# A fused GNN and GRU layer on eight cores: bias product, distances, PSUM banks and gate order rearranged

## What was changed

- The bias of the messages: the bias goes in as two rows of a zeroed 128x128 tile. GpSimd makes from it an f32r tile whose first row is the high part and whose second row is the rest, and TensorE multiplies it with a full f32r tile of ones. Before, it was a product over one partition in f32.
- The warm-up is 8 products, 2 more once the first statistics are done, the bias products, 2 more once the first rstd is done; none between the transposes.
- The distances come behind filter group 1 on TensorE, the factors for them behind pair_cd on VectorE; banks are dealt out anew, so that group 1 has banks 2 and 3.
- The reset gate and the candidate are worked in halves of 512, the update gate comes last in pieces of 512, 256, 256. The end is (z' - 1) * (n - h) and res + h, where before half_h was made and multiplied by z'.
- half_h and GpSimd's part in the end are gone.

```diff
-WARM_UP, WARM_MORE, WARM_FILL = 8, 2, 3
+WARM_UP, WARM_STATS, WARM_RSTD = 8, 2, 2
...
-        brow = sb("brow", [1, P])
+
+        brow, brow_hi, brow_low_row = sb("brow", [P, P]), sb("brow_hi", [P, P], f32r), sb("brow_low_row", [P, P])
+        brow_parts, ones_r = sb("brow_parts", [P, P], f32r), sb("ones_r", [P, P], f32r)
+        p_own, p_sum = sb("p_own", [P, QB]), sb("p_sum", [P, 2 * QB])
...
         B_TRANS, B_CONV1, B_MSG, B_SE, B_WARM = (0, 1), (2, 3), (4, 5), 6, 7
         B_GN = (4, 5)
-        B_OWN, B_PAIR = (1, 4, 1), (0, 5, 0)
-        B_DIST, B_AGG = (2, 3, 6, 7), (2, 3)
-        B_R, B_Z, B_IN = (6, 5, 6), (7, 1, 7), (4, 0, 2)
+        B_OWN, B_PAIR = (1, 2, 1), (0, 3, 0)
+        B_DIST, B_AGG = (6, 7, 4, 5), (6, 7)
+        B_R, B_IN, B_Z = (4, 5), (2, 0), (3, 1, 7)
 
...
+            pool.wait_ge(s_row, 16)
+            pool.tensor_scalar(brow_hi[:], brow[:], 1.0, 0.0, ALU.mult, ALU.add).then_inc(brow_hi_done, 1)
+            pool.wait_ge(ident_set, 1)
+            pool.wait_ge(brow_hi_done, 1)
+            pool.tensor_scalar(brow_low_row[:], brow_hi[:].bitcast(f32), ident[:, 1:2], 0.0, ALU.mult, ALU.add)\
+                .then_inc(brow_low_done, 1)
+            pool.wait_ge(brow_low_done, 1)
+            pool.tensor_tensor(brow_parts[:], brow[:], brow_low_row[:], ALU.subtract).then_inc(bias_set, 1)
             pool.wait_ge(rows_done, 1)
...
-            pool.wait_ge(h_done, 2)
-            for k in range(2):
-                pool.tensor_scalar(slots(half_h[:, halves(k)]), by_slot(h[:, halves(k)]), 0.5, 0.0, ALU.mult, ALU.add)\
-                    .then_inc(half_done, 1)
-
-            at = PIECES[0]
-            pool.wait_ge(half_done, 2)
-            pool.wait_ge(rh_done, 2)
-            pool.wait_ge(tz_act, 1)
-            pool.tensor_tensor(half_h[:, at], tz[:, at], half_h[:, at], ALU.mult).then_inc(zh_first, 1)
-            pool.wait_ge(zh_first, 1)
-            pool.tensor_tensor(res[:, at], res[:, at], half_h[:, at], ALU.add).then_inc(zr_first, 1)
...
-            act.dma_start(brow[:], bias_row).then_inc(s_row, 16)
+            act.wait_ge(brow_zero, 1)
+            act.dma_start(brow[0:2], bias_rows).then_inc(s_row, 16)
...
+            messages_evac(0)
+            act.wait_ge(s_wg, 16)
+            act.activation(wg_hi[:, HID], wg_raw[:, HID], ACT.Copy).then_inc(wg_hi_done, 1)
+            messages_evac(1)
...
             act.wait_ge(twice_rows_done, 1)
             act.wait_ge(base_f_done, 2)
-            act.activation(s_lin[:, 0], bank[B_SE][:, 0:N_NODE], ACT.Identity, bias=base_f[:, 0:1], scale=rows[:, 0:1])\
-                .then_inc(lin_act, 1)
-            act.activation(s_lin[:, 1], bank[B_SE][:, 0:N_NODE], ACT.Identity, bias=base_f[:, 1:2], scale=twice_rows[:, 0:1])\
-                .then_inc(lin_act, 1)
-            act.wait_ge(s_wg, 16)
-            act.activation(wg_hi[:, HID], wg_raw[:, HID], ACT.Copy).then_inc(wg_hi_done, 1)
-            for q in range(2):
-                act.wait_ge(ms_mm, q + 1)
-                act.activation(msg[:, half_tiles(q)], message_lot(q), ACT.Relu).then_inc(ms_act, 1)
+            space_line(0)
             act.wait_ge(ab_done, 1)
             act.activation(xa_hi[:, 0], dif_ab[:, 1, :, 0:UC], ACT.Copy).then_inc(xa_hi_done, 1)
+            space_line(1)
+            act.wait_ge(s02_done, 1)
+            act.activation(wa_hi[:, 0:4], w2_sum[:, S02], ACT.Copy).then_inc(wa_hi_done, 1)
...
+            aggregate_hi(0)
+            aggregate_hi(1)
             content_hi(2)
             reset_tanh(0)
-            update_tanh(0)
+            reset_tanh(1)
             cand_tanh(0)
-            reset_tanh(1)
-            update_tanh(1)
             cand_tanh(1)
-            reset_tanh(2)
-            update_tanh(2)
-            cand_tanh(2)
+            for q in range(len(PIECES)):
+                update_tanh(q)
...
+            def change(c):
+                at = halves(1 - c)
+                dve.wait_ge(cand_done, c + 1)
+                dve.tensor_tensor(slots(cand[:, at]), slots(cand[:, at]), by_slot(h[:, at]), ALU.subtract).then_inc(e_done, 1)
 
             def kept(q):
                 at = PIECES[q]
                 dve.wait_ge(tz_act, q + 1)
-                dve.wait_ge(cand_done, q + 1)
+                dve.wait_ge(e_done, min(q, 1) + 1)
                 dve.scalar_tensor_tensor(cand[:, at], tz[:, at], 1.0, cand[:, at], ALU.subtract, ALU.mult).then_inc(nk_done, 1)
 
             def update(q):
                 at = PIECES[q]
-                if q == 0:
-                    dve.wait_ge(zr_first, 1)
-                else:
-                    dve.wait_ge(zr_done, q)
+                dve.wait_ge(rh_done, 2)
                 dve.wait_ge(nk_done, q + 1)
                 dve.scalar_tensor_tensor(final[:, at], cand[:, at], -0.5, res[:, at], ALU.mult, ALU.add).then_inc(y_done, 1)
...
             dve.memset(ones[:], 1.0).then_inc(ones_set, 1)
+            dve.memset(brow[:], 0.0).then_inc(brow_zero, 1)
...
+            dve.wait_ge(ones_set, 1)
+            dve.tensor_copy(ones_r[:], ones[:]).then_inc(ones_r_set, 1)
...
             h_hi_part(0)
+            h_lo_part(0)
             h_hi_part(1)
-            h_lo_part(0)
...
+            dve.wait_ge(minus_rows_done, 1)
+            dve.wait_ge(sq_act, 1)
+            for k, row in ((0, 2), (1, 1)):
+                dve.wait_ge(lin_act, k + 1)
+                dve.scalar_tensor_tensor(factor[:, k], s_sq[:], minus_rows[:, row:row + 1], s_lin[:, k], ALU.mult, ALU.add)\
+                    .then_inc(factor_done, 1)
...
+            def residual(k):
+                dve.wait_ge(s_res, 16)
+                dve.tensor_tensor(slots(res[:, halves(k)]), slots(res[:, halves(k)]), by_slot(h[:, halves(k)]), ALU.add)\
+                    .then_inc(rh_done, 1)
+
+            dve.wait_ge(pair_mm, 1)
+            dve.wait_ge(own_act, 1)
+            dve.scalar_tensor_tensor(two(p_sum[:]), two(bank[B_PAIR[0]][:]), scale_c[:, 1:2], twice(p_own[:]),
+                                     ALU.mult, ALU.add).then_inc(ps_done, 1)
             dve.wait_ge(s_mask, 16)
             for b in range(CORE_B):
                 affinity(b)
+            base_sum(1)
             own_sum(1)
...
+            aggregate_lo(0)
+            base_sum(2)
+            aggregate_lo(1)
             own_sum(2)
             pair_sum(2)
-            for k in range(2):
-                dve.wait_ge(agh_done, k + 1)
-                dve.tensor_tensor(by_batch(agg_lo[:], k), in_bank(bank[B_AGG[k]][:]), by_batch(agg_hi[:], k).bitcast(f32),
-                                  ALU.subtract).then_inc(agl_done, 1)
             content_lo(2)
-            dve.wait_ge(half_done, 2)
-            dve.wait_ge(s_res, 16)
-            for k in (1, 0):
-                dve.tensor_tensor(res[:, halves(k)], res[:, halves(k)], half_h[:, halves(k)], ALU.add).then_inc(rh_done, 1)
+            residual(1)
             reset(0)
+            residual(0)
+            reset(1)
             candidate(0)
-            reset(1)
-            kept(0)
             candidate(1)
-            update(0)
-            carry(1)
-            carry_sum(1)
-            reset(2)
-            kept(1)
-            update(1)
-            carry(2)
-            carry_sum(2)
-            candidate(2)
-            kept(2)
-            update(2)
+            change(0)
+            change(1)
+            for q in range(len(PIECES)):
+                kept(q)
+                update(q)
 
...
-            def message_bias(q):
-                pe.matmul(message_lot(q), ones[0:1, :], brow[:].unsqueeze(1).to_broadcast([1, HALF_TILES, P]),
-                          start=True, stop=False)
...
             pe.wait_ge(ones_set, 1)
             warm(WARM_UP)
-            pe.wait_ge(s_row, 16)
+            pe.wait_ge(st_done, 2)
+            warm(WARM_STATS)
+            pe.wait_ge(ones_r_set, 1)
+            pe.wait_ge(bias_set, 1)
             for q in range(2):
-                message_bias(q)
-            warm(WARM_MORE)
+                pe.matmul(message_lot(q), ones_r[:], brow_parts[:].unsqueeze(1).to_broadcast([P, HALF_TILES, P]),
+                          start=True, stop=False)
+            pe.wait_ge(rstd_done, 1)
+            warm(WARM_RSTD)
             pe.wait_ge(ident_set, 1)
-            transpose_x(0, 2, 0)
-            warm(WARM_FILL)
-            transpose_x(1, 1, 1)
+            transpose_x(0, 2)
+            transpose_x(1, 1)
...
-            pe.wait_ge(factor_done, 2)
-            pe.wait_ge(lin_act, 2)
-            pe.wait_ge(c1_act, 2)
-            distances()
...
-            pe.wait_ge(gn_act, 1)
             filter_part(own_out(1), wa, xa, [(t if t < 4 else 12, 0, t) for t in range(5)]).then_inc(own_mm, 1)
-            pe.wait_ge(gn_act, 2)
             filter_part(pair_out(1, 0), wa, xa, [(4 + 2 * t, 1, t) for t in range(5)])
             filter_part(pair_out(1, 1), wa, xa, [(5 + 2 * t, 2, t) for t in range(4)]).then_inc(pair_mm, 1)
 
-            pe.wait_ge(own_act, 1)
```

(149 more changed lines are left out.)

2 lines of the change are left out of this document (removed).

## The computation

```python
h = relu(layernorm(x))                       # [32, 256, 128]
# conv branch
c = relu(bn1(conv1(h)))                      # kernel size 1
x_conv = relu(bn2(conv2(c)) + h)             # 17 taps
# message branch
s = h @ w_se.T + b_se                        # 3 features
dist = |s_n|^2 + |s_m|^2 - 2 s_n.s_m
A = exp(-dist) * adj
msg = relu(h @ w_msg.T + b_msg)
x_nmp = A @ msg
# GRU cell
gi = [x_conv, x_nmp] @ w_ih.T + b_ih
gh = h @ w_hh.T + b_hh
r, z = sigmoid(gi_r + gh_r), sigmoid(gi_z + gh_z)
n = tanh(gi_n + r * gh_n)
out = x + (1 - z) * n + z * h
```

## The kernel as it stood

| | |
|---|---|
| time, median of 3 (range) | 60.59 us (60.4 to 61.47) |
| the profiled execution's own time | 60.31 us |
| its span on the slowest core (core 2) | 58.5 us |
| spans of the eight cores | 54.9 to 58.5 us |
| busy: PE, VectorE, ScalarE, GpSimd | 50.2, 41.4, 25.4, 9.1 us |
| share of the chain that ended last | PE 78%, DVE 8%, ACT 5%, issue 3% |

### Its profile

How to read it: one execution, slowest core, us unless ns; L and a number is a source line. 1 busy time by engine, 2 the same in 40 slices (tenths; PEclk the granted TensorE clock), 3 DMA queues, 4 the chain that set the end, 5 groups by cost and what they waited for, 6 DMA issues and landing times.

```text
span 58.5 us, 819 instructions; the slowest of 8 cores (54.9 to 58.5 us)
## 1 busy us (share of the span) xinstructions
PE 50.2 (86%) x288; PEld 41.9 (72%) x288; DVE 41.4 (71%) x97; ACT 25.4 (43%) x46; POOL 9.1 (16%) x18
## 2 busy tenths in 40 slices
PE   2999999999999999992899999999999999980000
PEld 2994329995299888670999999988788899970000
DVE  1159962202999999999799999994492447999530
ACT  0434620404999289789980000403700945270300
POOL 4204792002900000000000000000000088000000
PEclk9999999999999999999999999999999999999996
DMA  0697989499900000000000000000000000022202
GB/s 0 197 210 147 292 292 331 158 222 431 395 31 0 11 6 0 0 0 0 0 0 0 0 0 0 11 0 0 0 0 0 0 0 0 0 83 97 90 4 86
DMA packets 1733, 4.52 MB, mean 77 GB/s; under 512 B 193, under 2 KB 1090, under 8 KB 1474
## 3 DMA queue, kind: packets, MB, share of 16 engines
q1 hardware_dynamic: 1440, 4.22, 23.5%
q10 hardware_dynamic: 290, 0.26, 1.4%
HBM read 3.96 MB, written 0.52 MB: 77 GB/s over the span
## 4 chain that ended last, share of the span: by engine, by line
PE 78%; DVE 8%; ACT 5%; issue 3%; DVEq 0%
PE bank L591 31%; PE bank L596 16%; PE bank L601 12%; PE bank L620 6%; ACT bank L260 3%; PE bank L627 3%; PE bank L617 3%; PE bank L610 3%; DVE cand L419 3%; DVE final L428 2%; PE bank L653 2%; DVE half_h L408 1%; ACT ghn L326 1%; PE bank L635 1%; ACT cand L278 1%
## 5 line engine op out<-in xcount | busy, mean ns | idle before, releaser
L601 PEld LDWEIGHTS bank<-ones 128*128 128x128 f32 x32 | 7.3, 326 | 2.5 <-issue 1.5
L601 PE MATMUL bank<-ones 128*128 128x128 f32 x32 | 8.2, 422 | 1.0 <-DVE ones L430 1.0
L231 POOL TENSOR_TENSOR half_h<-tz,half_h 128x512 f32<-128x512 f32 x1 | 1.3, 1304 | 30.7 <-ACT tz L273 30.7
L591 PE MATMUL bank<-xa_hi,wa_hi 128*128 128x256 f32 x14 | 4.1, 290 | 1.2 <-ACT ghn L326 1.2
L395 DVE SCALAR_TENSOR_TENSOR tr<-tr,ghn 128x256 f32<-128x256 f32 (+1 forms) x3 | 2.3, 774 | 3.0 <-ACT tr L268 3.0
L374 DVE CAST h_hi<-h 128x512 fp32r<-128x512 f32 x2 | 0.9, 426 | 4.7 <-ACT h L251 4.7
L591 PE MATMUL bank<-xa_lo,wa_hi 128*128 128x256 f32 x14 | 4.0, 285 | 0.0
L591 PE MATMUL bank<-xa_hi,wa_lo 128*128 128x256 f32 x14 | 4.0, 284 | 0.0
L264 ACT ACTIVATE xc_hi<-xc 128x512 fp32r<-128x512 f32 x2 | 1.3, 628 | 6.0 <-DVE xc L538 6.0
L596 PE MATMUL bank<-dif,w_sum 128*128 128x256 f32 x16 | 3.8, 379 | 0.0
L591 PEld LDWEIGHTS bank<-xa_hi,wa_hi 128*128 128x128 f32 x14 | 2.6, 188 | 1.6 <-issue 1.6
(11 more groups left out here) (126 smaller groups left out, 141.0 us busy)
## 6 DMA issues: line engine op xcount, KB each, us to landing
w_raw<-w SPq DMA_DIRECT2D x1, 1088.0 KB, 8.7
mask<-mask_t SPq DMA_DIRECT2D x1, 1024.0 KB, 4.8
wg_raw<-wg SPq DMA_DIRECT2D x1, 576.0 KB, 9.6
res<-x_chan SPq DMA_DIRECT2D x1, 512.0 KB, 5.6
xt<-x_tok ACTq DMA_DIRECT2D x2, 128.0 KB, 3.4
xt<-x_tok SPq DMA_DIRECT2D x2, 128.0 KB, 3.2
out<-final SPq DMA_DIRECT2D x1, 256.0 KB, 2.6
out<-final SPq DMA_DIRECT2D x2, 128.0 KB, 1.9
```

Of the source, the lines that this page charges most:

```text
L591: last = pe.matmul(out_, w, x, start=first and q == 0, stop=last_ and q == len(pairs) - 1)
L601: pe.matmul(bank[B_WARM][:, 0:P], ones[:], ones[:], start=True, stop=True)
```

## Measured

New time over old: 0.9325, so faster.

| | before | changed |
|---|---|---|
| time, median of 4 | 60.98 us (60.4 to 61.47) | 56.49 us (56.17 to 56.66) |
| ratio, 95% interval | | 0.9325 (0.9223 to 0.9427) |
| profiled execution | 60.31 us | 56.17 us |
| span, slowest core | 58.5 us (core 2) | 54.0 us (core 7) |
| spans of the eight cores | 54.9 to 58.5 us | 51.7 to 54.0 us |

The kernel is 4.5 us faster. The predicted 54.3 us lay 2.2 us lower, at a predicted gain of 6.3 us from 60.6 us. In some executions one die takes longer than the other or the whole runs slower; the ratios leave these out.

What follows compares the result with a forecast made beforehand. The prediction took TensorE to bound the kernel almost from end to end. It summed 3.4 + 1.2 - 0.4 + 2.1 = 6.3 us off 60.6 us, giving 54.3 us, range 52.5 to 57.5 us.

Steps and rivals of the forecast that it cites:

- Opening: Before conv1: every core starts conv1 near 9.5 us, the slowest gaining about 3.8 us, 3.4 us net of GpSimd's added work.
- three GpSimd operations of 128x128: On GpSimd ahead of rstd: the added operations cost perhaps 0.4 us of the gain before conv1.
- The bias products: On TensorE before conv1: two short dense f32r products take about 0.9 us at the slow rate, instead of 3.78 us.
- The clock: Conv1 to filter group 1: warm-up gaps keep the matmul rate low, doubling 13 us of products, near 67 us; slower 0.04.
- Middle: Around filter group 1: 1.2 us gained from a wait that goes, less 0.4 us allowed for new waiting on VectorE.
- 1.2 us wait of filter group 1: On TensorE: the wait for the ghn evacuation to free banks goes, with own banks and the distances behind: 1.2 us.
- new waiting: VectorE's work shifts forward with the earlier conv1 start and should just keep up; 0.4 us of loss allowed.
- End: Behind TensorE's last product: one tanh and two VectorE operations remain, 1.6 us instead of 3.7 us, 2.1 us gained.

## Review

### Why the time came out 2.2 us above the forecast, though the gain was of the kind forecast

The kernel went from 60.98 to 56.49 us. The main cause of the gain is not one thing: on the slowest core conv1 starts 1.5 us earlier (13.45 to 11.93 us), TensorE needs 1.1 us less from there to its last product, and what follows the last product is 1.85 us shorter. The largest single cause of what is missing from the forecast is that GpSimd, which now splits the bias row into two parts ahead of the rstds (the reciprocal standard deviations that the layer norm, and so conv1, needs), waits for that row to land. Of the 2.2 us 0.4 are no step of the change: the forecast started from 60.6 us, and the kernel before measured 60.98 us. The gain itself fell short by 1.8 us, 4.5 instead of 6.3.

**Opening, forecast 3.4 us, measured 1.5 us: the step that failed.** The forecast had every core start conv1 near 9.5 us, less 0.4 us lost to three GpSimd operations of 128x128. (From 13.45 to 9.5 are 3.95 us, where it wrote 3.8; that slip is small.) The operations took what was thought (0.30, 0.37 and 0.45 us). What was left out is the load they wait for. GpSimd took the bias row between 4.18 and 6.32 us, depending on the core, and the first rstd began 1.67 us later on seven of eight cores. The two cores with the earliest rows started conv1 at 9.47 and 10.01 us, near the forecast; the one with the latest row at 11.93 us, and it set the time. Between 9.47 and 11.93 us lie three things, for which the forecast had 0.4 us in all: the second rstd was held 1.1 us behind the bias operations; its input was itself ready 0.7 us later; and TensorE's low rate took 0.7 us more from that rstd to conv1. In the kernel before, the bias row was needed by TensorE alone, and the rstds began at 5.24 and 6.63 us on the slowest core, as GpSimd did not wait for the row. With GpSimd's rstds put ahead of its bias operations, and TensorE's bias products behind conv1, conv1 began between 8.79 and 10.10 us on all cores, and the time was 55.40 us. With the opening of before put back the time was 57.82 us, so the opening as it stands is worth 1.3 us in the time.

**The bias products: forecast about 0.9 us for the two, measured 0.70 to 1.20 us, depending on the core,** where they were 3.78 us on the slowest core: the size was about right.

**The clock, named in the forecast as the way to a slower kernel: present, but ahead of the stretch that was feared.** The fear was that gaps between the warm-up products leave TensorE at its low rate from conv1 to filter group 1. Conv1 took 1.95 to 2.19 us on all cores, so that stretch ran at the full rate, apart from its start on some. But the warm-up products and transposes ahead of conv1 ran at half rate on seven of eight cores (four warm-up products in 1.16 to 1.23 us, where core 5 had 0.71 us), and the forecast had nothing for that. On four of the seven TensorE had stood idle for 1.0 to 2.4 us ahead of the bias products, and the granted clock was 0.50 (1.2 GHz) until between 11 and 12 us. On the other three the rate had not yet risen since the start, though the granted clock reads 1.00. With five more warm-up products in the gap, a late core started conv1 0.7 us sooner behind its bias row, and the time was 55.78 us. When the rstds were put first without more warm-up, the low rate moved onto conv1 of six cores (3.33 instead of 1.98 us on one of them). With the rstds first and three more warm-up products it was gone from conv1, which began between 8.74 and 9.73 us, and the time was 54.36 us, 2.1 us less. That this lies within 0.1 us of the forecast 54.3 us is in part luck: that kernel has its bias products in another place, and the forecast was counted down from 60.6 us. In the Trainium skill, "TensorE: Matmul & The Clock Gate", the table of "Why this matters for your kernels", idle gaps between bursts of products are what sends the clock back to half rate, and longer ones than these. The four idle cores here agree with the direction (0.57 between 8 and 12 us on one), but not with the length: on core 1 the idle stretches ahead of the fall were 1.0 and 0.5 us.

**Middle, forecast 0.8 us, measured 1.1 us: right, by terms that were each off.** The forecast took off the 1.2 us wait of filter group 1 for the evacuation of ghn (the hidden part of the candidate), and allowed 0.4 us of new waiting for VectorE. The wait for ghn is gone. With the distances and banks of before put back it returned with 1.20 us, and conv1 to the last product took 39.31 instead of 37.89 us, so the new middle gives 1.4 us. The new waiting is 0.3 us: in the gates TensorE pauses that long until VectorE has made the low part of the second half of x_conv, and with the old gates put back the last product came that much sooner after conv1.

**End, forecast 2.1 us, measured 1.85 us: right.** Behind the last product one tanh and two VectorE operations remain. The forecast had 1.6 us for them, they took 1.88 us: the tanh begins at 49.87 us and ends at 50.34, and its result is used at 50.77 us, because VectorE is still at the piece before. With the old end put back the distance was 3.85 us (3.73 before), so it is the order of the work that makes it.

So from conv1 to the end the forecast had 2.9 us, and 2.95 us were measured (42.71 us before, 39.76 us after, on the same core 5). What the gain was short of lay in the opening.

### What to carry to other kernels

When an operation is put on a lightly used engine, read what it waits for, not only how long it lasts: an engine works in its written order, so a wait for a late load is passed on to all that stands behind it. Here 1.1 us of work in front of rstd held the first rstd for 3 us on the core whose load came last (its input was ready at 4.8 us, it began at 7.99), and the second, which conv1 needed last, for 1.1 us. Putting the short, critical operations first took it away. With eight cores the latest landing counts, and one core's trace doesn't show it; look at the same row on every core.

### What the runs showed of the hardware

- A load of two rows of 512 bytes was issued at 1.65 us and landed at 6.24 us on core 7, and was used between 4.18 and 6.32 us on the eight cores of one execution, while the loads of x and the weights ran beside it. The Trainium skill, "DMA: Bandwidth & Descriptors", section "Anatomy of one DMA", gives about 2 us of fixed cost for a transfer issued from GpSimd. This one was issued from ScalarE, and its trace shows 4.59 us. What makes it late on some cores was not tried.
- The granted clock also fell to 0.50 without a long gap. In the kernel before, four cores had it: core 0 from 7.7 to 11.1 us, behind one-row bias products and an idle gap of 0.55 us, and core 7 at 8.5 to 10.3 us without any idle gap in its timeline. In the changed kernel core 5, with a gap of 0.45 us, kept 1.00 and the full rate. The one-row products alone don't decide it, as cores 1 and 5 of the kernel before ran the same ones and kept 1.00; what does was not tested.
- The granted clock reads 1.00 also on products at the low rate: in the changed kernel the eight transposes took 1.99 us on core 0 at a reading of 1.00, and 1.91 us on core 7, where most of them lay at 0.50.
